# The first level of a block inverse, formed on VectorE from both triangles

## What was changed

The first level of the inverse is no longer written by PE from `z[:, 0]`. VectorE multiplies the products of keys by a second mask, `near`, which holds the other triangle's neighbours, adds both chunks' parts and the identity into `z[:, 0]`, and picks the first factors from there instead of from `x_ps`. PE copies `z[:, 0]` into `x_ps` in `couple_blocks(t, 1)`; `first_blocks`, with its product of two identities, is gone. The masks of levels 2 to 6 move into a function of their own, `masked_rest`, which comes later. In ScalarE's order `squared(t, 1)`, `xn_high`, `s_high(p, 1)` and `tanh_r(t, 0)` change places with their neighbours; in VectorE's, `y_added(p, 1)` and `s_low(p, 1)` part, and `gated_mix(t, 1)` goes ahead of `gate_mix(n, 1)`.

```diff
--- before.py
+++ after.py
@@ -102,6 +102,7 @@
         bias_kq = sb("bias_kq", [P, KQ])
         ident = sb("ident", [P, P])
         strict = sb("strict", [P, J, C], BF16)
+        near = sb("near", [P, J, C], BF16)
         couple = sb("couple", [P, LEVELS + 1, C], BF16)
         same = sb("same", [P, LEVELS + 2, C], BF16)
         below = sb("below", [P, 2 * C], BF16)
@@ -150,6 +151,7 @@
         z = sb("z", [P, LEVELS + 1, C])
         beta_b = z[:, 0:CC]
         ypick = sb("ypick", [P, J, C])
+        z_sum = sb("z_sum", [P, C])
         turn = sb("turn", [P, 2, C])
         ox, lastT = turn[:, 0], turn[:, 1]
         inv = halves("inv", [P, J, C])
@@ -239,7 +241,10 @@
         z_done = sem("z_done")
         z_begun = sem("z_begun")
         z_cut = sem("z_cut")
-        y0_mm = sem("y0_mm")
+        near_done = sem("near_done")
+        near_parts = sem("near_parts")
+        seed_sum = sem("seed_sum")
+        seeded = sem("seeded")
         picked = sem("picked")
         yT_mm = sem("yT_mm")
         t_done = sem("t_done")
@@ -705,25 +710,23 @@
                 if main:
                     relu(t, 1)
                     turned_blocks(t, 3)
+                    squared(t, 1)
                 if nxt:
                     key_part(n)
+                if main:
+                    turned_blocks(t, 4)
                 if prev:
                     s_high(p, 1)
+                if main:
+                    tanh_r(t, 0)
                 if nxt:
                     xn_high(n)
-                if main:
-                    turned_blocks(t, 4)
-                    squared(t, 1)
-                if nxt:
                     key_high(n, 0)
                 if main:
-                    tanh_r(t, 0)
                     turned_blocks(t, 5)
-                if main:
                     tanh_r(t, 1)
                 if nxt:
                     key_high(n, 1)
-                if nxt:
                     gate_part(n)
                 if main:
                     turned_blocks(t, 6)
@@ -978,6 +981,7 @@
                 if t.off == 0:
                     dve.wait_ge(consts, 1)
                     dve.wait_ge(same_done, 2)
+                    dve.wait_ge(near_done, 1)
                     dve.wait_ge(bias_mm, 2)
                 src = a_ps.rearrange("p (j k q) -> p j k q", j=J, k=2)
                 if t.off == 0:
@@ -986,22 +990,30 @@
                 if not (isinstance(t.pair, int) and t.off < 1):
                     dve.wait_ge(t_lo, t.nth(1, 0))
                 V.scalar_tensor_tensor(ypick, keys, -LR, strict, ALU.mult, ALU.mult).then_inc(z_parts, 1)
+                V.scalar_tensor_tensor(turn, keys, -LR, near, ALU.mult, ALU.mult).then_inc(near_parts, 1)
                 V.tensor_tensor(at32, queries, strict[:, 1].unsqueeze(1).to_broadcast([P, J, C]),
                                 ALU.mult).then_inc(at_ev, 1)
+                dve.wait_ge(near_parts, t.nth(1, 1))
+                V.tensor_tensor(z[:, 0], turn[:, 0], turn[:, 1], ALU.add).then_inc(seed_sum, 1)
                 dve.wait_ge(z_parts, t.nth(1, 1))
-                V.tensor_tensor(turn[:, 0], ypick[:, 0], ypick[:, 1], ALU.add).then_inc(z_done, 1)
+                dve.wait_ge(seed_sum, t.nth(1, 1))
+                V.tensor_tensor(z_sum, ypick[:, 0], ypick[:, 1], ALU.add).then_inc(z_done, 1)
+                V.tensor_tensor(z[:, 0], z[:, 0], ident, ALU.add).then_inc(seeded, 1)
                 dve.wait_ge(z_done, t.nth(1, 1))
-                V.tensor_tensor(z[:, 0:2], turn[:, 0].unsqueeze(1).to_broadcast([P, 2, C]), couple[:, 0:2],
-                                ALU.mult).then_inc(z_begun, 1)
-                V.tensor_tensor(z[:, 2:LEVELS + 1], turn[:, 0].unsqueeze(1).to_broadcast([P, LEVELS - 1, C]),
+                V.tensor_tensor(z[:, 1], z_sum, couple[:, 1], ALU.mult).then_inc(z_begun, 1)
+                dve.wait_ge(seeded, t.nth(1, 1))
+                V.tensor_tensor(ypick, z[:, 0].unsqueeze(1).to_broadcast([P, 2, C]), pick[:, 0],
+                                ALU.mult).then_inc(picked, 1)
+
+            def masked_rest(t):
+
+                dve.wait_ge(z_done, t.nth(1, 1))
+                V.tensor_tensor(z[:, 2:LEVELS + 1], z_sum.unsqueeze(1).to_broadcast([P, LEVELS - 1, C]),
                                 couple[:, 2:LEVELS + 1], ALU.mult).then_inc(z_cut, 1)
 
             def pick_factors(t, i):
 
-                if i == 1:
-                    dve.wait_ge(y0_mm, t.nth(1, 1))
-                else:
-                    dve.wait_ge(x_up, t.nth(LEVELS, i - 1))
+                dve.wait_ge(x_up, t.nth(LEVELS, i - 1))
                 V.tensor_tensor(ypick, x_ps[:, 0:C].unsqueeze(1).to_broadcast([P, 2, C]), pick[:, i - 1],
                                 ALU.mult).then_inc(picked, 1)
 
@@ -1087,15 +1099,16 @@
                 if main and not begun:
                     masked(t)
                     v_rows(t, 1)
-                if main:
-                    pick_factors(t, 1)
                 if begun:
+                    masked_rest(t)
                     stats(n)
                     gate_mix(t, 0)
                     gate_mix(t, 1)
                     pick_factors(t, 2)
                 if prev:
                     qg_low(p)
+                if main and not begun:
+                    masked_rest(t)
                 if main:
                     gate_low(t, 0)
                     gate_low(t, 1)
@@ -1117,12 +1130,13 @@
                 if main:
                     pick_factors(t, 4)
                 if prev:
-                    s_low(p, 1)
                     y_added(p, 1)
                 if nxt:
                     key_mix(n, 0)
                 if main:
                     pick_factors(t, 5)
+                if prev:
+                    s_low(p, 1)
                 if nxt:
                     key_mix(n, 1)
                 if main:
@@ -1134,12 +1148,18 @@
                 if nxt:
                     key_low(n, 1)
                     gate_mix(n, 0)
+                if main:
+                    gated_mix(t, 1)
+                if nxt:
                     gate_mix(n, 1)
-                if main:
-                    gated_mix(t, 1)
 
             first = Tile(0, 0)
             block_masks()
+            dve.wait_ge(consts, 1)
+            dve.wait_ge(same_done, 2)
+            for j in range(J):
+                last = V.tensor_tensor(near[:, j], couple[:, 0], strict[:, 1 - j], ALU.mult)
+            last.then_inc(near_done, 1)
             dve.wait_ge(cols_ld, 16)
             V.tensor_copy(beta_b, cols[:, 1].unsqueeze(2).to_broadcast([P, CC, P])).then_inc(beta_bc, 1)
             stats(first)
@@ -1376,18 +1396,13 @@
                     last = mm(dst, kqT[:, j, 2], both, False, True)
                 last.then_inc(g_mm, 1)
 
-            def first_blocks(t):
-
-                pe.wait_ge(z_begun, t.nth(1, 1))
-                nc.tensor.matmul(x_ps[:, 0:C], z[:, 0], ident, start=True, stop=False, skip_group_check=True)
-                nc.tensor.matmul(x_ps[:, 0:C], ident_r, ident_r, start=False, stop=False,
-                                 skip_group_check=True).then_inc(y0_mm, 1)
-
             def couple_blocks(t, i):
 
                 pe.wait_ge(picked, t.nth(LEVELS, i))
                 if i == 1:
                     pe.wait_ge(at_ev, t.nth(1, 1))
+                    pe.wait_ge(z_begun, t.nth(1, 1))
+                    nc.tensor.matmul(x_ps[:, 0:C], ident, z[:, 0], start=True, stop=False, skip_group_check=True)
                 if i == 2:
                     pe.wait_ge(z_cut, t.nth(1, 1))
                 mm(a_ps[:, 0:C], z[:, i], ypick[:, 0], True, True)
@@ -1492,7 +1507,6 @@
                 products(t)
                 k_half(t, 0, 0)
                 through_keys(p)
-                first_blocks(t)
                 k_half(t, 0, 1)
                 couple_blocks(t, 1)
                 k_half(t, 1, 0, (0, 1))
```

More of the change, by code:

```diff
@@ L1136, in step @@
                     gate_mix(n, 0)
-                    gate_mix(n, 1)
                 if main:
                     gated_mix(t, 1)
+                if nxt:
+                    gate_mix(n, 1)
             first = Tile(0, 0)
             block_masks()
+            dve.wait_ge(consts, 1)
[3 more added lines that the diff above has]
+            last.then_inc(near_done, 1)
             dve.wait_ge(cols_ld, 16)
```

## The program it belongs to

```python
xn = layernorm(x)                                   # x: 2 x 4096 x 512, fp32
h = layernorm(xn) * gamma + beta
keys, values, queries = h @ Wk.T + bk, h @ Wv.T + bv, h @ Wq.T + bq    # 64, 512, 64 wide
def step(W, q_t, k_t, v_t):                         # W starts at 0, 512 x 64
    y_t = W @ q_t
    W = W - 0.01 * outer(W @ k_t - v_t, k_t)
    return W, y_t
s = xn + y                                          # y: all y_t
xr, xk = mu_r * xn + (1 - mu_r) * x_prev, mu_k * xn + (1 - mu_k) * x_prev   # x_prev: xn, one token back
g = silu(sigmoid(xr @ W_r) * (square(relu(xk @ W_k)) @ W_v))
out = x + s * g
```

## Baseline

| | |
|---|---|
| median of 3 runs | 1200.53 us (1199.99 to 1201.1) |
| profiled execution, own time | 1202.5 us |
| its span | 1200.7 us |
| PE busy | 1176.4 us (98%) |
| DVE (VectorE) busy | 911.1 us (76%) |
| ACT (ScalarE) busy | 679.3 us (57%) |
| POOL (GpSimd) busy | 579.5 us (48%) |
| chain that ended last | PE 72%, DVE 19%, issue 7%, ACT 1% |
| mean granted clock | 0.998 |

### Its profile

How to read it: one execution, slowest core, us unless ns; L and a number is a source line. 1 busy time by engine, 2 the same in 40 slices (tenths; PEclk the granted TensorE clock), 3 DMA queues, 4 the chain that set the end, 5 groups by cost and what they waited for, 6 DMA issues and landing times.

```text
span 1200.7 us, 21458 instructions
## 1 busy us (share of the span) xinstructions
PE 1176.4 (98%) x7016; PEld 1027.6 (86%) x7016; DVE 911.1 (76%) x1859; ACT 679.3 (57%) x1466; POOL 579.5 (48%) x629
## 2 busy tenths in 40 slices
PE   6899999999999999999999999999999999999998
PEld 5788888888888888888888888888888888888886
DVE  8867877778877778777778777788777787777874
ACT  7655555654566555556555565555565555655553
POOL 2644455535444545455454545454554445553534
PEclk9999999999999999999999999999999999999999
DMA  5111110111101111101111001111011111011000
GB/s 195 36 44 54 44 54 18 44 52 48 48 20 51 44 52 44 52 17 52 44 52 44 33 37 44 52 44 52 17 52 44 52 44 45 25 44 52 26 35 36
DMA packets 29796, 55.39 MB, mean 46 GB/s; under 512 B 2384, under 2 KB 3024, under 8 KB 29776
## 3 DMA queue, kind: packets, MB, share of 16 engines
q1 hardware_dynamic: 28800, 54.53, 12.5%
q10 hardware_dynamic: 976, 0.60, 0.2%
HBM read 38.35 MB, written 16.78 MB: 46 GB/s over the span
## 4 chain that ended last, share of the span: by engine, by line
PE 72%; DVE 19%; issue 7%; ACT 1%; DVEq 0%; POOL 0%; POOLq 0%; ACTq 0%
PE f_ps L1222 43%; DVE mix L916 8%; PE y_ps L1222 8%; PE s_ps L1460 6%; PE a_ps L1222 4%; DVE act L916 3%; DVE g L1043 3%; PE x_ps L1399 2%; PE f_ps L1256 2%; PE b_ps L1429 2%; DVE xkT_lo L832 2%; DVE ypick L1005 1%; PE a_ps L1394 1%; PE b_ps L1366 1%; PE a_ps L1366 1%
## 5 line engine op out<-in xcount | busy, mean ns | idle before, releaser
L1005 DVE TENSOR_TENSOR ypick<-x_ps,pick 128x256 f32<-128x256 f32 x192 | 80.8, 421 | 210.9 <-PE x_ps L1399 210.8
L419 POOL TENSOR_TENSOR v_lo<-v,v_hi 128x512 fp32r<-128x512 f32 x64 | 82.6, 1291 | 200.7 <-ACT v_hi L528 200.7
L434 POOL TENSOR_TENSOR actT_lo<-act,actT_hi 128x512 fp32r<-128x512 f32 x64 | 92.1, 1440 | 171.5 <-ACT actT_hi L661 170.4
L528 ACT ACTIVATE turn<-a_ps 128x256 f32<-128x256 f32 x192 | 73.1, 381 | 173.7 <-PE a_ps L1394 173.7
L1222 PE MATMUL f_ps<-xkT_hi,wfk_lo 128*128 128x256 f32 x512 | 151.6, 296 | 0.0
L1222 PE MATMUL f_ps<-xkT_lo,wfk_hi 128*128 128x256 f32 x512 | 144.6, 283 | 0.0
L1222 PE MATMUL f_ps<-xkT_hi,wfk_hi 128*128 128x256 f32 x512 | 144.5, 282 | 0.0
L916 DVE SCALAR_TENSOR_TENSOR mix<-xt,rest_mu,mix 128x256 f32<-128x256 f32 x128 | 142.3, 1152 | 0.8 <-ACT mix L528 0.8
L440 POOL TENSOR_TENSOR o<-o,g 128x512 f32<-128x512 f32 x62 | 85.5, 1379 | 98.2 <-DVE o L1056 98.2
L1222 PE MATMUL f_ps<-wr_hi,xrT_lo 128*128 128x512 f32 x256 | 112.6, 440 | 0.0
L1222 PE MATMUL f_ps<-wv_hi,xnT_lo 128*128 128x512 f32 x256 | 108.2, 423 | 4.0 <-DVE g L1043 1.1
(11 more groups left out here) (206 smaller groups left out, 3454.8 us busy)
## 6 DMA issues: line engine op xcount, KB each, us to landing
x_in<-x SPq DMA_DIRECT2D x32, 512.0 KB, 3.3
x_res<-x SPq DMA_DIRECT2D x32, 512.0 KB, 4.1
out<-o SPq DMA_DIRECT2D x64, 256.0 KB, 2.0
stage<-Wv_t SPq DMA_DIRECT2D x2, 512.0 KB, 7.4
g<-Wfk_t SPq DMA_DIRECT2D x2, 512.0 KB, 10.8
x_res<-Wfv_t SPq DMA_DIRECT2D x2, 512.0 KB, 13.8
gate_r<-Wr_t SPq DMA_DIRECT2D x1, 512.0 KB, 11.7
o<-Wr_t SPq DMA_DIRECT2D x1, 512.0 KB, 12.6
```

Source lines behind the costliest of these rows:

```text
L419: nc.gpsimd.tensor_tensor(v[t.par][1][:, j], v32, v[t.par][0][:, j].bitcast(F32), ALU.subtract).then_inc(v_lo, 1)
L434: nc.gpsimd.tensor_tensor(actT[1][:, half], act32[:, half], actT[0][:, half].bitcast(F32), ALU.subtract).then_inc(act_lo, 1)
L528: return nc.scalar.activation(out_, in_, ACT.Copy, **kw)
L1005: V.tensor_tensor(ypick, x_ps[:, 0:C].unsqueeze(1).to_broadcast([P, 2, C]), pick[:, i - 1], ALU.mult).then_inc(picked, 1)
```

## Forecast, written ahead of the run

The prediction took PE to bound the kernel, its chain of waits giving it 72% of the span. From 1200.5 us it took 3.5 (identity product) and 2 (`gated_mix` wait), added 1 (start masks): 1196 us, range 1189 to 1202.

## Timing with the edit

New time over old: 1.0096, so slower.

| | before | after |
|---|---|---|
| median | 1200.32 us (1199.99 to 1201.1) | 1212.34 us (1210.22 to 1212.85) |
| ratio to before | | 1.0096, 95% interval 1.0078 to 1.0113 |
| profiled execution, own time | 1202.5 us | 1212.85 us |
| its span | 1200.7 us | 1211.0 us |
| one tile, steady state | 36.57 us | 36.86 us |

The change makes the kernel about 12 us slower, 1.0%, and the interval of the ratio excludes 1. "One tile" is the distance from one product with `fold` (PE's first of `through_keys`) to the next, taken over 30 tiles of the trace. The 10.3 us between the two spans are 1.2 us up to the first of these products, 30 times 0.29 us, and 0.5 us in the last tile.

The account below looks back on a forecast made before the run.

Parts of the forecast that it names:

- VectorE's row of work ahead of the sixth pick: Before the sixth pick, `s_low` lengthens VectorE's row; last couplings start 0.2 us late per tile, 1203 us; chance of slower 0.13.
- The saved product of two identities: In `first_blocks`, PE's pass over `ident_r` goes: 0.11 us in each of 32 tiles, 3.5 us in all.
- The added VectorE work: Before the first couplings, about 0.7 us more per tile, counted as nothing because 2.9 us lie before PE starts `couple_blocks`.
- PE's wait for `gated_mix` at the end of a tile: At the tile's end, PE's 0.32 us wait goes, at most 10 us in all; most returns later, 2 us counted.
- the time of the copy: At the tile's end, `kq_copy` slides from 571.98 to about 572.6, so transposes needing it, at 572.95, start hardly earlier.
- The start: At the kernel's start, masks formed ahead of the first tile's statistics give back about 1 us.

## Looking back

### Why the prediction was wrong

The prediction was 1196 us by a sum of four terms, and the kernel took 1212.34 against 1200.32 us. At each of the six levels VectorE picks two factors (a pick), PE multiplies them (the couplings) and adds the product. The mix operations are VectorE's token shift, `mix<-xt,rest_mu,mix`; two of them stand between the fifth and the sixth pick. Distances between PE's starts, mean of seven tiles between 400 and 700 us of each trace, tell where a tile's 0.29 us went:

| from, to (us) | before | after | new arithmetic, old order | old arithmetic, new order | after, `s_low` ahead of the fifth pick |
|---|---|---|---|---|---|
| fifth level's product, last couplings | 1.61 | 2.19 | 1.61 | 2.19 | 1.62 |
| last couplings, sixth level's product | 4.53 | 4.62 | 4.51 | 4.62 | 4.51 |
| sixth level's product, transposes of keys and queries | 2.02 | 1.76 | 2.02 | 1.76 | 1.75 |
| these, products of keys | 5.98 | 6.04 | 5.99 | 6.01 | 6.02 |
| products of keys, first couplings with `z` | 4.52 | 4.42 | 4.40 | 4.52 | 4.40 |
| first couplings, first level's product | 3.07 | 3.09 | 3.09 | 3.07 | 3.09 |
| first level's product, fifth level's product | 14.85 | 14.75 | 14.85 | 14.76 | 14.75 |
| sum | 36.58 | 36.87 | 36.48 | 36.93 | 36.15 |

- **The step that failed, and the main cause: VectorE's row of work ahead of the sixth pick, which the sum put at nothing.** PE waits 0.58 us for the sixth pick in each tile and takes 0.09 us more for the products behind it. The new order has VectorE form the state's low part (`s_low`, 0.68 us) between the fifth and the sixth pick. The two mix operations behind it then run beside two GpSimd operations, the first ending 0.29 us behind the end of one, the second 0.29 us behind the end of the other. The sixth pick comes 4.63 us behind the fifth instead of 3.94. Two runs show it: with that one call moved ahead of the fifth pick the kernel took 1191.73 us, and with the call left there but GpSimd's second output operations cut to 8 of 512 columns (most of half of the output left out) it took 1190.81 us.
- **What of this is new against the kernel before.** The mix operations ran beside GpSimd there too, for 3.67 us together against 3.77 us, so of the 0.69 us some 0.60 are `s_low` itself (from its start to the start of the operation behind it) and 0.10 the pair. The contention explains why there was no room for it: with `s_low` ahead of the fifth pick the same two operations took 0.87 us, and the sixth pick waited for PE. The wait can be added up from the rows: 0.69 us more from pick to pick, 0.10 us by which PE comes sooner, less the 0.26 us that the pick had to spare (ended at 602.76, taken up at 603.02), and 0.06 us from the pick's end to PE's start (571.62 to 571.68), make an estimate of 0.59 us against 0.58 measured.
- **The size given to that step.** The prediction had named the longer row as the strongest way to a slower kernel, but at 0.2 us a tile and 1203 us, without a row for it. The rows of the kernel before have both numbers: `s_low` takes 0.69 us, and the pick had 0.26 us to spare.
- **The saved product of two identities: right.** 0.11 us a tile was forecast. With the new arithmetic and the old order a tile takes 36.47 us against 36.57, and the whole kernel 1199.96 us.
- **The added VectorE work costs nothing in a steady tile: right.** With the new arithmetic alone VectorE is busy 37.7 us longer (948.8 against 911.1), and the first couplings do not wait for it: from the products of keys to them PE takes 0.12 us less, not more.
- **PE's wait for `gated_mix` at the end of a tile: gone, and worth more than was counted.** The prediction expected most of it to return as a wait for the copy of keys and queries. PE takes 0.26 us less in that stretch in each tile, some 8 us in all, where 2 us were counted. What was off here was the time of the copy: it was to slide by 0.6 us, as far as the transposes behind it, and it slid by 0.3 us, from 1.04 us behind the start of the sixth level's product (570.94 to 571.98) to 1.34 us (576.30 to 577.64). Of the wait that comes in its place little is left: PE starts the transposes at 578.06, where the six products ahead of them, at 0.23 us a step from 577.68, would have allowed 577.91.
- **The start: mis-sized.** About 1 us was forecast for the masks formed there. With the new arithmetic alone the first product of `through_keys` starts 1.6 us later than before, and the last tile takes 0.5 us more. The masks are only 0.46 us of it (PE's first transposes start at 9.73 instead of 9.27); the second couplings of the first tile are 1.38 us late (40.27 against 38.89), behind a pick for which PE waits 5.3 us. The new order gives 1.1 us back at the start when it stands alone; which of its moves does so was not tried.

Without its one bad place the full change is faster than was forecast: 36.15 us a tile and 1191.73 us. The 0.10 us less between the first and the fifth level's product, which come with the new order alone, are a wait that went. Before, PE's first product with GpSimd's low part of the squares came 0.13 us behind the instruction ahead of it and 0.15 us behind the end of GpSimd's operation; with the new order it comes 0.03 us behind that instruction, and GpSimd's operation has ended 3.4 us ahead of it. The 0.02 to 0.06 us more between the transposes and the products of keys are not explained by a run.

### What to carry to other kernels

Before work is moved into a row between two steps of a chain, compare its length with the slack of the consumer at the end of the row, here 0.68 us against 0.26, and not with the idle share of the engine (VectorE was idle for 24% of the span). Where GpSimd runs beside VectorE, look also at which operations of the row will then start behind a GpSimd operation: with the 0.60 us of `s_low` ahead of them two operations of 0.48 us lasted 2.33 and 1.52 us, and without it 0.87 us together. An operation with slack to spare goes into the idle time ahead of the step that opens the row.

### What the runs showed of the hardware

A mix operation of VectorE (two tensors and a column from SBUF, 128x256 fp32) takes 0.48 us alone. Started behind a GpSimd operation it ended 0.29 us behind the end of that operation, whatever its length (2.21 and 1.48 us; in the kernel before 0.28 us, behind 1.30 and 2.38 us). That is less than its own 0.48 us, which suggests that a part of it is done before it is let through; no run here tests that. It goes the other way too: with the mix operations first (`s_low` ahead of the fifth pick), GpSimd's `xn_low` started at 558.19, under the second of them (to 558.63), and took 2.50 us instead of 2.21. `s_low`, which reads one operand from PSUM and one from SBUF, kept 0.68 or 0.69 us in every place it was put. In the full change its last 0.25 us lay beside `xn_low` (567.35 to 567.60), and `xn_low` took its 2.21 us all the same.
